# One program for the expert and the attention stage, with the attention's prologue among the last 36 expert tiles

### What is the reference?

```python
xn = layernorm(x)
# attention: 16 heads of 16, rope on q and k, a bias by distance, causal softmax
q, k, v = (heads_split(xn @ W) for W in (Wq, Wk, Wv))
q, k = rope(q), rope(k)
scores = einsum('bhqd,bhkd->bhqk', q, k) / sqrt(HD) + bias
s = (softmax(where(causal, scores, -1e9)) @ v) @ Wo
# experts: 8, each row goes to its best 2
top_v, top_i = top_k(softmax(xn @ router.T), 2); top_v /= top_v.sum(-1)
ffn = sum over the row's two experts of top_v * (silu(gate) * up @ down.T),  gate, up = split(xn @ gu.T)
out = x + s * silu(ffn)
```

### What was edited?

Stages B and C become one program with one set of semaphores and no barrier between. The expert tiles use five PSUM banks: two for gate and up, one each for the transposes of x, the transposes of h and the down projection; the other three are the attention's ring. The tanh, the product and h share one buffer; y has four buffers, and its stores go from GpSimd's to SyncE's queue. The first 100 tiles run as before in a loop. In the last 36, each engine does a tile and then the prologue steps listed for that tile, in the same order on each engine. The row table of the gather is formed between tiles 102 and 111; GpSimd sets the ones of the key stacks instead of VectorE, and its first gather waits for all expert stores. The stacks of q and k become one tensor for each of four units. Cut to the core:

```diff
-        xt_ps, gu_ps, ht_ps, y_ps = (ps[:, 2 * n:2 * n + 2] for n in range(4))
+        gu_ps = ps[:, 0:2, :]
+        xt_ps, ht_ps, y_ps = (ps[:, 2 + n, 0:D] for n in range(3))
...
+        TAIL = 36
+        TB = NX - TAIL
+        fill = [(at, -3, ("ring", it)) for at, it in zip((0, 0, 1, 1), PROJ)]
+        fill += [(at, -2, ("ring", it)) for at, it in zip((4, 6), QKT)]
+        fill += [(at, -2, ("ring", it)) for at, it in zip((6, 7, 8, 9), PROJ)]
+        fill += [(8, -2, ("p1", c)) for c in range(2)]
+        fill += [(at, -1, ("ring", it)) for at, it in zip((13, 14), QKT)]
+        fill += sorted([(14 + n * 17 // NMAX, -1, ("ring", it)) for n, it in enumerate(MAXI)]
+                       + [(at, -1, ("ring", it)) for at, it in zip((15, 17, 19, 21), PROJ)]
+                       + [(17, -1, ("p1", c)) for c in range(2)], key=lambda st: st[0])
+        fill += [(32, -1, ("ring", ("mT",)))]
+        fill_sp = [(10, -2, ("stack", 0)), (12, -2, ("stack", 1)), (14, -2, ("stack", 2)),
+                   (19, -1, ("stack", 0)), (21, -1, ("stack", 1)), (23, -1, ("stack", 2)), (35, -1, ("m",))]
...
+        def tiles(eng, body, step, todo):
+
+            for t in range(2 * U):
+                body(t // U, t % U)
+            with eng.Fori(2, TB // U) as i:
+                for j in range(U):
+                    body(i, j)
+            r = {u: 0 for u in range(START, 0)}
+            for k in range(TAIL):
+                body((TB + k) // U, k % U)
+                for at, u, st in todo:
+                    if at != k:
+                        continue
+                    if st[0] == "ring":
+                        st = (*st, r[u])
+                        r[u] += 1
+                    step(u, 0, u % NG, st)
...
+            def store_tile(t, j):
+                sp.wait_ge(fy_ready, t + 1)
+                sp.dma_start(ys[bass.ds(t * P, P), :], fy[:, j % U, :]).then_inc(fy_stored[j % U], 16)
+
+            def tile(i, j):
+                load_tile(i, j)
+                store_tile(i * U + j - 5, j - 5)
...
+            def transpose_x(i, jj):
+                t, j = i * U + jj, jj % U
+                pe.wait_ge(fx_loaded[j], (i + jj // U) * 16 + 16)
+                if not fixed(t) or t >= 1:
+                    pe.wait_ge(fxT_ready, t)
...
+            def down(t, j, e):
+                pe.wait_ge(fhT_ready, t + 1)
+                if not fixed(t) or t >= 1:
+                    pe.wait_ge(fy_ready, t)
...
+            def swiglu(t, j):
+                v.wait_ge(fth_ready, t + 1)
+
+                V.scalar_tensor_tensor(out=fth[:, j % 2, :], in0=fth[:, j % 2, :], scalar=1.0,
+                                       in1=gu_ps[:, j % 2, 0:F], op0=ALU.add, op1=ALU.mult).then_inc(fga_ready, 1)
+                v.wait_ge(fga_ready, t + 1)
+                V.tensor_tensor(fth[:, j % 2, :], gu_ps[:, j % 2, F:2 * F], fth[:, j % 2, :],
+                                ALU.mult).then_inc(fh_ready, 1)
...
             pool.wait_ge(yrow_ready, 4)
+            for n in range(U):
+                pool.wait_ge(fy_stored[n], 16 * (NX // U))
             for u in range(NU):
                 body(u)
```

More of the change, by code:

```diff
@@ L721, in phase_c @@
         xT = att["xT"]
-        qst = sb("qst", [P, NG, G, S], BF16)
-        kst = sb("kst", [P, NG, G, S], BF16)
+        wgu, wd = ffn["wgu"], ffn["wd"]
+        fx, fxT, fth, fhT, fy = (ffn[n] for n in ("x", "xT", "th", "hT", "y"))
+        gu_ps = ps[:, 0:2, :]
+        xt_ps, ht_ps, y_ps = (ps[:, 2 + n, 0:D] for n in range(3))
+        qst = [att["late"].get(f"qst{j}") or sb(f"qst{j}", [P, G, S], BF16) for j in range(NG)]
+        kst = [att["late"].get(f"kst{j}") or sb(f"kst{j}", [P, G, S], BF16) for j in range(NG)]
         vst = sb("vst", [P, NG, T, G, 2 * HD])
@@ L784, in phase_c @@
         cn_stored = sem("cn_stored")
-        NW = 4 + 2 * H
+        fx_loaded = [sem(f"fx_loaded{n}") for n in range(U)]
+        fxT_psum = sem("fxT_psum")
+        fxT_ready = sem("fxT_ready")
+        fgu_psum = sem("fgu_psum")
+        fth_ready = sem("fth_ready")
+        fga_ready = sem("fga_ready")
+        fh_ready = sem("fh_ready")
+        fhT_psum = sem("fhT_psum")
+        fhT_ready = sem("fhT_ready")
+        fy_psum = sem("fy_psum")
+        fy_ready = sem("fy_ready")
+        fy_stored = [sem(f"fy_stored{n}") for n in range(U)]
         tab_loaded = sem("tab_loaded")
@@ L873, in plan @@
         def plan(u):
-            fixed = isinstance(u, int)
             todo = []
-            if not fixed or -1 <= u < NU - 1:
+            if u < NU - 1:
                 todo += [*zip(MAX_AT, MAXI), (MT_AT, ("mT",))]
-            if not fixed or -2 <= u < NU - 2:
+            if u < NU - 2:
                 todo += [*zip(QKT_AT, QKT)]
-            if not fixed or u < NU - 3:
+            if u < NU - 3:
                 todo += [*zip(PROJ_AT, PROJ)]
-            if fixed and u < 0:
-                split = [("ring", it) for _, it in todo if it in QKT]
-                if split:
-                    split += [("p1", c) for c in range(2)]
-                late = [("ring", it) for _, it in todo if it in MAXI or it == ("mT",)]
-                proj = [("ring", it) for _, it in todo if it in PROJ]
-                return split + late[:12] + proj + late[12:]
             out = []
@@ L893, in plan @@
                 here = [("ring", it) for at, it in todo if at == n]
-                if n == 0 and (not fixed or u >= 1):
+                if n == 0 and u >= 1:
                     ring_here = len(here)
@@ L898, in plan @@
                 out += here
-                if n == P1_AT and any(it in QKT for _, it in todo):
+                if n == P1_AT and u < NU - 2:
                     out += [("p1", 0), ("p1", 1)]
@@ L902, in plan @@
                     out.append(("gate",))
-                out += [("step", *st) for st in OWN[n:n + 1]]
-            return [st[1:] if st[0] == "step" else st for st in out]
-        plans = {u: plan(u) for u in range(START, NU)}
-        def plan_of(u):
-            return plans[u if isinstance(u, int) and u in plans else 1]
-        def ring_of(u):
-            return [st[1] for st in plan_of(u) if st[0] == "ring"]
-        NI = len(ring_of(1))
-        assert NI % NR == 0 and all(len(ring_of(u)) == NI for u in (-1, 0, 1))
@@ L917, in phase_c @@
-        NFILL = sum(len(ring_of(u)) for u in range(START, -1))
+                out += OWN[n:n + 1]
+            return out
+        TAIL = 36
[5 more added lines that the diff above has]
+        fill += [(at, -1, ("ring", it)) for at, it in zip((13, 14), QKT)]
@@ L919, in ring_no @@
+        plans = {u: plan(u) for u in range(NU)}
+        plans.update({u: [st for _, w, st in fill if w == u] for u in range(START, 0)})
+        ring_seq = [(u, st[1]) for u in range(START, NU) for st in plans[u] if st[0] == "ring"]
+        first_no = {u: next((n for n, (w, _) in enumerate(ring_seq) if w == u), len(ring_seq))
+                    for u in range(START, NU)}
+        assert [(u, st[1]) for _, u, st in fill if st[0] == "ring"] == ring_seq[:first_no[0]]
         def ring_no(u, r):
-            if isinstance(u, int) and u < -1:
-                return sum(len(ring_of(w)) for w in range(START, u)) + r
@@ L923, in ring_no @@
-            short = NI - len(ring_of(NU - 3)) if isinstance(u, int) and u == NU - 2 else 0
-            return u * NI + (NI + NFILL - short + r)
+            return first_no[u] + r
         def bank_no(u, r):
-            return ring_no(u if isinstance(u, int) else 1, r) % NR
+            return (first_no[u] + r) % NR
         def run(body):
-            for u in range(START, NU):
+            for u in range(NU):
                 body(u, u // NG, u % NG)
@@ L936, in steps @@
             r = 0
-            for st in plan_of(u):
+            for st in plans[u]:
                 if st[0] == "ring":
@@ L976, in store, with body @@
                              .rearrange("(t p) d -> p t d", p=P), cn[:]).then_inc(cn_stored, 16)
+            def body(u, i, j):
+                if u >= 1:
+                    store(u - 1, (j - 1) % NG, i if j else i - 1)
+                if u < NU - 2:
+                    for n in range(3):
+                        load_stack(u + 2, (j + 2) % NG, n)
+                if u < NU - 1:
+                    load_m(u + 1, (j + 1) % NG)
+                if j == 0 and i < B - 1:
+                    load_x(i + 1)
+                store_gate(u)
@@ L978, in _ @@
+            def tile(i, j):
+                load_tile(i, j)
+                store_tile(i * U + j - 5, j - 5)
+            for j in range(U):
+                load_tile(0, j)
+            for dst, name in ((wqkv, "wqkv"), (cos, "cos"), (sin, "sin")):
+                sp.dma_start(dst[:], cst[name]).then_inc(att["loaded"], 16)
+            sp.dma_start(xT[:], xT_dram[0]).then_inc(att["loaded"], 16)
             sp.dma_start(slot[:], slots_dram.rearrange("b p s -> p b s")).then_inc(tab_loaded, 16)
@@ L979, in _ @@
```

(248 more changed lines are left out.)

343 lines of the change are left out of this document (67 added, 276 removed).

### What did one profiled run look like?

The page is one execution under the profiler, slowest core; times in us unless marked ns, Lnnn a source line. Parts: engine busy times, 40 slices in busy tenths (PEclk is TensorE's granted clock), DMA queues, the critical chain, the costliest instruction groups (busy, mean ns, idle before and its releaser), DMA issues. The chain is left out here.

```text
span 2089.0 us, 36526 instructions
## 1 busy us (share of the span) xinstructions
PE 1754.7 (84%) x10133; PEld 933.1 (45%) x10134; DVE 1513.2 (72%) x4710; ACT 1058.0 (51%) x2307; POOL 952.5 (46%) x1018
## 2 busy tenths in 40 slices
PE   4452699999996898899899899899889989988767
PEld 3341366666664344444444444444434444432255
DVE  6564233333336888989989999999888998999445
ACT  1110233333332366666666676676666667666522
POOL 3777211111114356556556656656555555563200
PEclk7555899999998799999999999999999999999889
DMA  5775333322223353353444344344345344443099
GB/s 192 263 271 188 135 110 105 105 95 85 85 86 52 52 92 52 72 98 57 72 89 65 67 90 69 65 91 70 60 84 76 57 93 72 62 72 52 26 330 324
DMA packets 178649, 218.48 MB, mean 105 GB/s; under 512 B 60567, under 2 KB 136602, under 8 KB 176460
## 3 DMA queue, kind: packets, MB, share of 16 engines
q1 hardware_dynamic: 159308, 164.84, 36.7%
q0 software_dynamic: 19200, 51.93, 7.1%
HBM read 95.70 MB, written 76.69 MB: 83 GB/s over the span
## 5 line engine op out<-in xcount | busy, mean ns | idle before, releaser
L1269 ACT ACTIVATE c_prob<-c_ps 128x512 f32<-128x512 f32 (+2 forms) x1248 | 646.9, 567 | 253.2 <-DVE c_ps L1208 228.6
L1071 PE MATMUL c_ps<-c_qst,c_kst 99*128 99x512 bf16 (+3 forms) x1536 | 438.4, 337 | 42.2 <-ACT c_prob L1269 28.2
L1208 DVE TENSOR_TENSOR c_ps<-c_ps,att_bias 128x240 f32<-128x240 f32 (+2 forms) x896 | 380.4, 438 | 114.8 <-PE c_ps L1071 103.3
L1052 PE MATMUL c_ps<-c_kst,c_qst 96*128 96x512 bf16 (+3 forms) x1536 | 416.2, 338 | 20.9 <-DVE c_mp L1178 15.9
L1178 DVE CUSTOM_DVE_ANT_1 c_ps<-c_ps,att_biasT 128x512 f32<-128x512 f32 x600 | 408.5, 707 | 18.7 <-PE c_ps L1052 16.0
L1082 PE MATMUL c_ps<-c_prob,c_vst 128*32 128x512 f32 (+3 forms) x3072 | 329.3, 501 | 45.5 <-ACT c_prob L1269 43.7
L1071 PEld LDWEIGHTS c_ps<-c_qst,c_kst 99*128 99x128 bf16 x1536 | 134.6, 98 | 403.7 <-ACT c_prob L1269 225.1
L589 PE MATMUL b_ps<-ffn_wgu,b_xT 128*128 x544 | 258.0, 597 | 0.7 <-ACT b_xT L637 0.4
L673 DVE SCALAR_TENSOR_TENSOR b_ga<-b_th,b_ps 128x256 f32<-128x256 f32 x136 | 57.3, 421 | 275.4 <-ACT b_th L644 275.4
L562 POOL DMA_DIRECT2D tiles_y<-b_y x136 | 73.5, 540 | 349.1 <-DVE b_y L686 348.7
L1183 DVE TENSOR_REDUCE c_mp<-c_ps 128x1 f32<-128x384 f32 (+3 forms) x352 | 217.0, 633 | 0.0
(11 more groups left out here) (142 smaller groups left out, 2223.3 us busy)
## 6 DMA issues: line engine op xcount, KB each, us to landing
c_qst<-c_part SPq DMA_DIRECT2D x192, 128.0 KB, 4.8
c_kst<-c_part SPq DMA_DIRECT2D x192, 128.0 KB, 5.8
b_xt<-queue_x SPq DMA_DIRECT2D x136, 128.0 KB, 2.0
tiles_y<-b_y POOLq DMA_DIRECT2D x136, 128.0 KB, 2.2
a_xb<-in_x SPq DMA_DIRECT2D x8, 1024.0 KB, 6.2
xT<-a_xT SPq DMA_DIRECT2D x8, 1024.0 KB, 12.1
att_xT<-xT SPq DMA_DIRECT2D x8, 1024.0 KB, 5.6
gate<-c_z SPq DMA_DIRECT2D x32, 256.0 KB, 2.4
```

The lines of the kernel that those rows point to most:

```text
L1052: ins = M.matmul(bank[:, c:c + keys], qst[0:KROWS, j % NG, h, qt * P:(qt + 1) * P], kst[0:KROWS, j % NG, h, k0:k0 + keys], start=True, sto ...
L1071: ins = M.matmul(st_ps[q % NS][:, at:at + e - c], kst[0:KROWS + MROWS, j, h, kt * P:(kt + 1) * P], qst[0:KROWS + MROWS, j, h, kt * P + c:k ...
L1208: V.tensor_tensor(near, near, bias[:, j * G + h:j * G + h + per, 0:w], ALU.add).then_inc(biased, 1)
L1269: nc.scalar.activation(prob[:, at:at + per, c:e], st_ps[q % NS][:, 0:per * (e - c)].rearrange("p (h k) -> p h k", h=per), ACT.Exp).then_in ...
```

### How long did it take before?

| | before |
|---|---|
| median of 3 runs | 2089.55 us (2084.04 to 2090.08) |
| the profiled execution's own time | 2090.67 us |
| its span | 2089.0 us, mean granted clock 0.923 |
| PE, DVE, ACT, POOL busy | 84%, 72%, 51%, 46% of the span |

### Did it help?

The edit saved 0.8% of the run time.

The kernel takes 2069.28 us (median of 9 runs, 2065.77 to 2076.67), against 2089.09 us for the kernel before in the same runs: ratio 0.992, 95% interval 0.9902 to 0.9938. That is 19.8 us faster by the medians and 16.7 by the ratio, where 34.5 were forecast. The time lies inside the range, near its upper end.

The account below looks back on a forecast made before the run. TensorE was taken to bound the expert stage, followed by a 73 us hole. Filling it gains 33.5 us and the first unit's full-clock start perhaps 1: 2089.5 - 34.5 = 2055 us, range 2043 to 2071.

Parts of the forecast that it names:

- Filling the hole: Between expert stage and attention: moving the prologue among the last 36 tiles turns 73 us into 39.5, a gain of 33.5 us.
- What the prologue costs among the tiles: Last 36 expert tiles: projections 17.5 us, maximum matmuls 13, transposes at most 3, together 33.5, plus 6 us for waits.
- The sum: Whole kernel: hole gain of 33.5 us and perhaps 1 us from the first attention unit, 2089.5 - 34.5 = 2055 us.
- One PSUM bank each for the two transposes and the down projection: Expert tiles: costs no time, as a 0.37 us copy empties each bank long before the next tile's write.
- The first attention unit: Start of the attention: begins at full clock without warm-up, perhaps 1 us gained; its later gather start held even.
- the sentence on the other side: All 136 expert tiles: single banks, in-place buffers or SyncE stores might expose one copy each, 50 us, giving 2105 us.

### Why was the prediction right about the hole and wrong about the gain?

**Filling the hole: right.** Between the last expert tile and the first score matmul of the attention lay 73 us in which the attention's prologue ran alone, with TensorE busy for 10.8 and 15.4 of 20 us in two windows there, at granted clocks of 0.67 and 0.50. The prediction said that 39.5 us of them would be left once the prologue stood among the last 36 of the 136 expert tiles, as TensorE was full there and would do the prologue's matmuls on top; a gain of 33.5 us. Read from the tanh of one tile to another, the stretch from tile 100 to the first score matmul took 182.4 us before and 145.8 after: 36.6 us gained. With the prologue put behind the last tile again, in the same merged program, the hole was back and the kernel took 2099.27 us, more than the 2089 before.

**What the prologue costs among the tiles: put too high, which hid a loss.** The sum put 33.5 us of matmuls there and 6 us of waits for the three-bank ring and for GpSimd, 39.5 us together. The last 35 tile steps grew by 32.8 us (105.6 to 138.4), and 5.9 of these were a wait of another kind, for late loads of x: with each store issued one tile later, and little else changed, the steps took 132.4 us. So what the sum had in mind cost 26.9 us. A projection among the tiles added 1.30 us (two made a tile 5.62 us long instead of 3.02) where 1.46 was put; the rest I have not taken apart. That the net gain came near the forecast is partly luck: the sum was 12.6 us too high, and the late loads and a hole that gave back 69.4 us instead of 73 took 9.5 of them.

**One PSUM bank each for the two transposes and the down projection: right.** It was said to cost nothing, as each bank is emptied well before its next use. Tiles 72 to 100 take 84.5 us, against 84.7 before.

**The first attention unit: not as forecast.** It was to start at full clock and need no warm-up, worth 1 us. In fact the granted clock was 0.50 from 700 to 704 us, right behind the first score matmul at 698.8, and 0.71 in the next 4 us. The time from that matmul to the output projection fell by 0.8 us (1281.6 to 1280.8), but it lies between 1280.3 and 1282.0 us in all profiled kernels, so the agreement shows nothing.

**The step that failed: the stores on SyncE's queue, which the sum held to be free.** They appear only in the sentence on the other side, as one exposed copy of 0.37 us in each of 136 tiles, 50 us. It was another mechanism and another price. SyncE's queue issues in order, and the store of a tile waits until its y is there; the x load of a later tile stood behind that wait. Its lead, from issue to use, fell from 10.9 us to 3.9, and to 2.2 where two table loads stood between, against 2.07 us of landing. So every fourth tile between tiles 8 and 72, the stretch in which SyncE also loads the attention's tables, took about 3.86 us instead of 3.02, 13.8 us in 16 turns; in the last 36 tiles the same order cost 5.9 us.

**The first eight tiles: 3.1 us that the sum left out, and not lost to the stores.** The fifth x load stands ahead of every store. Since the change two small loads for the gather, of slots and logit differences, stand ahead of it, and it landed 8.9 us after the first tanh instead of 7.0; behind 3.45 us of idle time TensorE then did four matmuls in 3.53 us, at a granted clock of 0.76 in that window. With each store one tile later the same four took 1.98 us at a clock of 1.00, and the first eight tiles 26.0 us from tanh to tanh instead of 28.5; with the two loads on GpSimd's queue as well they took 25.2, against 25.4 before the change. How much of it the loads themselves cost stays open.

**The main cause of the measured outcome:** the spread prologue won 36.6 us net, the order in SyncE's queue gave back 13.8 us in the table loop, and the first eight tiles gave back 3.1. With the store behind each load one tile later, a change of one number and of the loop bounds that follow from it, the kernel took 2051.68 us, 17.6 less than with the change as made; with only the loop's stores put back on GpSimd's queue it took 2056.26 us. In both, the table loop took 193.4 us, against 193.6 before the change and 207.4 with it. The tables' traffic is the same in both, so it is not the cause. What remains of the difference between the two profiles is 3.6 us by which the expert stage happened to start later in the profile after, and the 0.8 us in the attention.

I had read before predicting that SyncE sat waiting for 204 us in all at the x load, and took this as room for one more issue a tile. It was room in rate. What the kernel lived on was the lead, and the lead is set by what stands ahead in the queue and what that waits for.

### What carries over to other kernels?

When a DMA is moved to another engine's queue, list what that queue waits for in program order and work out the lead of every prefetch behind it: issue to use, against landing. A queue with idle time can still have no lead left. Work that ran alone at a low clock was worth spreading among a stage that keeps TensorE full, even though it is paid there: here 69.4 us of the hole went for 32.8 us among the tiles. If a result falls short, a ruler of one instruction per tile shows in which stretch.

### What did the runs show of the hardware that I had not expected?

A late operand cost more than its lateness: x landed at 306.70 us and the transpose followed at 306.84, on time to within 0.02 us, yet the next matmuls started 0.74 us later than usual, as the register load of the expert's number stands behind the transpose in TensorE's queue and had not been done ahead. It began at 306.95 us; in the kernel before, the one for a tile at the same place had begun 1.02 us ahead of the transpose.

The x load, usually landed in 2.0 us, took 4.5 to 4.8 us behind six stack loads. At the start of the stage the fifth took 7.5 and 8.4 us where it was issued right behind the loads of the attention's weights and constants, and 4.5 to 4.7 us where it was issued later.

The granted clock fell early in the expert stage after 3.45 us in which TensorE had no work (0.76 from 240 to 244 us; four matmuls took 3.53 us there and 1.98 in a kernel where it stayed at 1.00). It fell again as the attention began, to 0.50, after eight microseconds in which TensorE was busy for 5.28.
